# A delta rule's output stage: where its weights are loaded, and what its VectorE does first

**Profile.** The page is one execution under the profiler, slowest core; times in us unless marked ns, Lnnn a source line. Parts: engine busy times, 40 slices in busy tenths (PEclk is TensorE's granted clock), DMA queues, the critical chain, the costliest instruction groups (busy, mean ns, idle before and its releaser), DMA issues. The chain is left out here.

```text
span 1805.5 us, 43958 instructions
## 1 busy us (share of the span) xinstructions
PE 1717.6 (95%) x17222; PEld 1301.9 (72%) x17222; DVE 976.4 (54%) x3148; ACT 635.8 (35%) x1884; POOL 344.7 (19%) x424
## 2 busy tenths in 40 slices
PE   7999999789999799999999998999999889999997
PEld 4777777789998555555555554677777678999996
DVE  4666666466764547676676765566666572111110
ACT  3666676444443100000000001666666641111111
POOL 1111111145564000000000001111111012333332
PEclk7999999999999989999999999999999999999998
DMA  3100101600000100000000000110104125666662
GB/s 116 37 25 26 37 25 39 180 12 4 3 3 4 30 8 1 1 1 1 0 1 1 1 1 24 30 32 25 37 25 155 63 94 162 179 191 173 177 178 60
DMA packets 55545, 97.45 MB, mean 54 GB/s; under 512 B 7888, under 2 KB 32848, under 8 KB 55344
## 3 DMA queue, kind: packets, MB, share of 16 engines
q1 hardware_dynamic: 47856, 85.34, 14.8%
q0 software_dynamic: 7488, 9.32, 3.2%
HBM read 86.25 MB, written 9.31 MB: 53 GB/s over the span
## 5 line engine op out<-in xcount | busy, mean ns | idle before, releaser
L1220 PE MATMUL switch_m_ps<-switch_held_wqkv,switch_xnT 128*128 128x384 f32 x1024 | 362.5, 492 | 0.0
L1220 PEld LDWEIGHTS switch_m_ps<-switch_held_wqkv,switch_xnT 128*128 128x128 f32 x1024 | 190.7, 193 | 137.0 <-issue 47.3
L475 ACT ACTIVATE x_probs<-x_masked,x_negpeak 128x256 f32<-128x256 f32 x512 | 253.4, 498 | 34.8 <-DVE x_negpeak L579 34.7
L579 DVE CUSTOM_DVE_ANT_0 x_masked<-x_score_ps,x_unmask 128x256 f32<-128x256 f32 x512 | 193.6, 417 | 85.5 <-PE x_score_ps L398 85.1
L1382 DVE SCALAR_TENSOR_TENSOR switch_qkv<-switch_m_ps,switch_route,switch_qkv 128x384 f32<-128x384 f32 x240 | 148.2, 618 | 113.4 <-PE switch_m_ps L1220 111.6
L1580 PEld LDWEIGHTS self_out_ps<-self_in_place,moe_held_w 128*128 128x128 f32 x1248 | 146.8, 193 | 2.7 <-DVE self_in_place L1624 0.8
L1580 PE MATMUL self_out_ps<-self_in_place,moe_held_w 128*128 128x128 f32 x1248 | 147.2, 277 | 0.6 <-DVE self_in_place L1624 0.6
L408 PE MATMUL x_turn_ps<-res_ident,x_probs 128*128 128x128 f32 x1024 | 142.2, 276 | 4.4 <-DVE x_probsT L586 4.1
L408 PEld LDWEIGHTS x_turn_ps<-res_ident,x_probs 128*128 128x128 f32 x1024 | 115.7, 143 | 38.1 <-issue 18.1
L1443 DVE SCALAR_TENSOR_TENSOR res_x<-switch_o_ps,switch_route,res_x 128x256 f32<-128x256 f32 x256 | 123.9, 484 | 32.4 <-PE switch_o_ps L1260 25.4
L1615 ACT ACTIVATE self_in_place<-self_out_ps 128x512 f32<-128x512 f32 x78 | 46.6, 597 | 257.3 <-PE self_out_ps L1580 257.3
(11 more groups left out here) (293 smaller groups left out, 2727.8 us busy)
## 6 DMA issues: line engine op xcount, KB each, us to landing
moe_held_w<-in_L_ffn_w SPq DMA_DIRECT2D x39, 1024.0 KB, 5.5
x_ctxT<-in_ctx_T SPq DMA_DIRECT2D x32, 512.0 KB, 3.8
moe_held_w<-in_L_ffn_w SPq DMA_DIRECT2D x1, 8192.0 KB, 27.1
switch_held_wo<-in_L_ffn_o_proj SPq DMA_DIRECT2D x1, 2048.0 KB, 17.8
out<-res_x SPq DMA_DIRECT2D x8, 256.0 KB, 2.5
rows<-self_normed SPq DMA_DIRECT2D x8, 256.0 KB, 2.4
res_x<-in_x SPq DMA_DIRECT2D x2, 896.0 KB, 8.5
moe_held_xs<-rows,moe_held_source POOLq DMA_INDIRECT x39, 2.9
```

Of the source, the lines that this page charges most:

```text
L475: ins = nc.scalar.activation(probs[n][:, j, b, :], masked[n][:, j, b, :], ACT.Exp, bias=negpeak[n][:, j, b:b + 1], scale=-1.0, accum_out=t ...
L579: ins = nc.vector.tensor_tensor_reduce(masked[n][:, j, b, :], score_ps[j][:, b * KEYS:(b + 1) * KEYS], unmask[:, :], 1.0, HUGE, ALU.add, A ...
L1220: mm = nc.tensor.matmul(m_ps[e % M_BANKS][:, 0:3 * FFN_HEAD], xnT[:, u, k, :], wqkv[:, e, k, :], start=k == 0, stop=k == KC - 1)
```

**Timings so far.**

| what | value |
|---|---|
| time, median of 3 runs | 1805.84 us (1801.65 to 1810.05) |
| the profiled execution's own time | 1807.33 us |
| its span in the profile | 1805.5 us |
| mean granted TensorE clock | 0.977 of full speed |
| TensorE matmul busy | 1717.6 us (95%) |
| VectorE busy | 976.4 us (54%) |
| ScalarE busy | 635.8 us (35%) |
| `delta_output`, first to last engine instruction | 591.2 to 625.2 us of the span |

**Reference program.**

```python
def _L0_attn_ref(x, Wq, Wk, Wv, Wb, conv_q_w, conv_k_w, conv_v_w, rms_w, Wo):
    ...
    S, Os = jax.lax.scan(step, S0, (Qc, Kc, Vc, Bc))
    o = Os.transpose(1, 0, 3, 2, 4).reshape(B, L, H, D)
    o = o * jax.lax.rsqrt(jnp.mean(o * o, axis=-1, keepdims=True) + EPS) * rms_w
    o = o.reshape(B, L, P) @ Wo
    ...
x = x + _L0_attn_ref(_layernorm(x, axis=-1), ...)
```

**Modification.**

`wo` and `rms_w` become tiles of `DeltaWeights`, and their two transfers are appended to its ten, with a semaphore of their own. In `delta_output`, SyncE's block goes; VectorE goes from the scales straight to the first pair of tiles, and multiplies `rms_w` into `wo` behind it; TensorE waits for that product ahead of a multiplication by `wo`, and no longer ahead of the first turn. `keep_busy` at the start has 6 multiplications in place of 16.

```diff
@@ class DeltaWeights
+        self.wo, self.rms_w = st.sb("wo", [P, KC, DIM]), st.sb("rms_w", [P, 1])
+        self.loaded, self.for_output = st.sem("loaded"), st.sem("for_output")
...
     def load(self, eng):
...
+        eng.dma_start(self.wo[:], self.a["L0_attn_Wo"].rearrange("(k p) n -> p k n", p=P)).then_inc(self.for_output, 16)
+        eng.dma_start(self.rms_w[:], self.a["L0_attn_rms_w"]).then_inc(self.for_output, 16)
@@ def delta_output(nc, res, w)
-            @block.sync
-            def _(sp):
-                sp.dma_start(wo[:], a["L0_attn_Wo"].rearrange("(k p) n -> p k n", p=P)).then_inc(s_w, 16)
-                sp.dma_start(rms_w[:], a["L0_attn_rms_w"]).then_inc(s_w, 16)
-                sp.wait_ge(s_w, 32)
...
                 def tail(t, p):
+                    pe.wait_ge(s_wo, KC)
                     pe.wait_ge(s_normedT, t + 1)
...
-                keep_busy(nc, res.ident, out_ps[0], 16)
-                pe.wait_ge(s_scale, KC + 1)
+                keep_busy(nc, res.ident, out_ps[0], 6)
                 two_at_a_time(pe, head, tail, tail_first=True)
...
                         ALU.mult).then_inc(s_normed, 1)
+                    if isinstance(u, int) and u == 0:
+                        dve.wait_ge(w.for_output, 32)
+                        for k in range(KC):
+                            nc.vector.tensor_scalar(wo[:, k, :], wo[:, k, :], rms_w[:, 0:1], None,
+                                                    ALU.mult).then_inc(s_wo, 1)
...
                 nc.vector.reciprocal(scale[:], root[:]).then_inc(s_scale, 1)
-                dve.wait_ge(s_w, 32)
-                for k in range(KC):
-                    nc.vector.tensor_scalar(wo[:, k, :], wo[:, k, :], rms_w[:, 0:1], None, ALU.mult).then_inc(s_scale,
-                                                                                                              1)
-                dve.wait_ge(s_scale, KC + 1)
+                dve.wait_ge(s_scale, 1)
                 two_at_a_time(dve, head, tail)
```

More of the change, by code:

```diff
@@ L661, in __init__ @@
         self.root_power = st.sb("root_power", [P, 2 * D_HEADS])
-        self.loaded = st.sem("loaded")
+        self.wo, self.rms_w = st.sb("wo", [P, KC, DIM]), st.sb("rms_w", [P, 1])
+        self.loaded, self.for_output = st.sem("loaded"), st.sem("for_output")
     def load(self, eng):
@@ L970, in _, with delta_output @@
                     dve.wait_ge(s.reduced[l], UNITS)
-def delta_output(nc, res, a):
+def delta_output(nc, res, w):
     with ExitStack() as ctx:
         st = Stage(nc, ctx, "dout")
-        wo, rms_w = st.sb("wo", [P, KC, DIM]), st.sb("rms_w", [P, 1])
+        wo, rms_w = w.wo, w.rms_w
         root, scale = st.sb("root", [P, TILES, D_HEADS]), st.sb("scale", [P, TILES, D_HEADS])
@@ L981, in delta_output @@
         turn_ps, out_ps = ([st.ps(f"{n}{i}") for i in range(2)] for n in ("turn", "out"))
-        s_w, s_mean, s_root, s_scale = (st.sem(n) for n in ("weights", "mean", "root", "scale"))
+        s_mean, s_root, s_scale, s_wo = (st.sem(n) for n in ("mean", "root", "scale", "wo"))
         s_normed, s_turn, s_normedT, s_out, s_x, s_stats = (st.sem(n) for n in ("normed", "turn", "normedT", "out",
@@ L2038, in perceiver @@
                         delta_rule(nc, res, delta, lambda sp: load_switch(sp, res, a) if "s" in stages else None)
-                        delta_output(nc, res, a)
+                        delta_output(nc, res, delta)
                 if "s" in stages:
```

**Outcome.** About level: a run takes 0.17% less time than it did.

The changed kernel took 1801.87 us (median of 20 runs, 1795.73 to 1809.36), against 1805.95 us for the kernel before (20 runs). The ratio is 0.9983 with a 95% interval of 0.9975 to 0.9992, so 3.1 us less (1.4 to 4.5 us): a small gain, clear of noise, and well inside 0.5%. The profiled execution of the changed kernel took 1805.96 us and its span is 1804.1 us, 1.4 us shorter than before.

A forecast was written before the change was run, and what follows sets the result against it. A chain over VectorE in the output stage's first few microseconds was taken to set the end. The first pair's 2.6 us earlier start gave 1805.8 - 2.6 = 1803.2 us, the clock counted as nothing; range 1798.5 to 1807.5 us.

The forecast's parts named there:

- The start of the stage: Output stage: with weights loaded a stage earlier, first pair and first output multiplication come 2.6 us earlier, at 593.4 and 595.5.
- The product off the path: VectorE, output stage: the weights' product, 0.62 us behind the first pair, ends at 594.7, before the output multiplication at 595.5.
- The earlier transfers: Delta rule's loads: the two added transfers stand behind its ten, which do not wait for them; no cost.
- The clock: Output stage, 598 to 602 us: clock expected to fall again, counted as nothing; if it holds, 1.7 us more gained.
- The strongest way to be slower: Output stage, 602 to 625.2 us: clock stays low, up to 17 us more, about 1820 us; slower by over 0.5%: 0.03.

**Why the prediction was right in its time and wrong about the clock.**

The forecast was 1803.2 us within 1798.5 to 1807.5, and a difference of less than 0.5%; measured were 1801.87 us, and 3.1 us less than before (1.4 to 4.5 us) by the ratio of the runs. That the time was met is in part luck: the range would have held a kernel that gained nothing (1805.95 us) as well, and the runs cannot tell the forecast gain of 2.6 us from the 4.28 us that the output stage itself gained.

The main cause of the gain is the wait for the output weights, which had been loaded at the stage's own start and now are loaded a stage earlier. With that load moved alone, and the order of the work left as it was, the output stage (from VectorE's first instruction to GpSimd's first of the next stage) fell from 34.83 to 31.17 us, 3.66 of the 4.28 us that the whole change takes off it; 1.97 us of them are the earlier start that comes with the wait gone (2.00 us), and 1.69 us the clock that no longer fell behind it.

- *The start of the stage.* The forecast was that the first pair of tiles and the first output multiplication come 2.6 us earlier. This held: the pair starts 2.04 us into the stage in place of 4.65, the first output multiplication at 4.13 in place of 6.81 us.
- *The product off the path.* The forecast was that the product of the weights ends before its first use. This held: it starts at 596.54 us and takes 0.61 us, and the multiplication that uses it starts at 598.02 us, held by ScalarE's copy. Compared with the load moved alone, this order, with 6 identity multiplications in place of 16, made the stage 0.62 us shorter.
- *The earlier transfers.* The forecast was that they delay nothing, as the delta rule does not wait for them. Nothing contradicts it: with the load moved alone the delta rule began at 330.5 us of the span, in the kernel before at 330.6 us. The Trainium skill, in "DMA: Bandwidth & Descriptors", section "Rules for kernel authors", advises to issue a transfer early and to wait on its semaphore late. The trace agrees: VectorE's wait was 2.00 us and is none now.
- *The clock: the step that failed.* The prediction read the idle time ahead of the first turn as 1.5 us against 1.78 before, called that "little less, so I expect the clock to fall again and count nothing for it". The idle time is 1.30 us, as the turn came 2.7 us earlier and the identity work took 1.58 us where the forecast had 1.4, and the clock stayed at 1.00 in both traces of the changed kernel. That is worth 1.60 us in this stage (26.42 us behind the first output multiplication in place of 28.02). The prediction had priced it well, at 1.7 us, and put it in the wrong case. No row of the prediction told what the clock does between no idle time and 1.78 us of it, so the choice was a guess. That TensorE's lack of work ahead of the first turn brings the fall was shown from both sides: the kernel before with 22 identity multiplications in place of 16 had 0.67 us of idle time, kept its clock, and its stage took 33.38 us, with the wait still in it; the changed kernel with none of its 6 had 4.20 us, lost the clock, and its stage took 31.98 us. Both edits move the idle time and the amount of identity work together. A fall by chance in each execution does not fit: it came in both traces of the kernel before and in neither of the changed one. But the two traces of the changed kernel count as one case. From 15 to 16 us of the span, ahead of all that was changed, their granted clock was 1.00 and that of the other five traces 0.50. Whether 1.30 us of idle time also keeps the clock in an execution that starts like those five is not shown.
- *The strongest way to be slower*, a clock that stays low through the rest of the stage, did not come. Even with no identity work at all the fall ended after about 3.4 us.

In the Trainium skill's "TensorE: Matmul & The Clock Gate", section "Loop structure matters more than you think", multiplications that each wait long for a transfer run cold. The trace agrees in the direction: the clock was at 0.58 behind the wait for the weights, and at 1.00 without it; but with the wait left in (2.23 us) and TensorE given 22 identity multiplications it was at 1.00 too, so here it was TensorE's idle time and not the wait as such.

So the stage gained 4.28 us, and the kernel 3.1 us by the ratio of its runs, with an interval (1.4 to 4.5 us) that holds both. Whether the whole 4.28 reach the end in each execution is open: in both traces of the changed kernel the cross-attention ahead ended 2.4 us later than in the first trace of the kernel before, with a clock of 0.50 near 322 us, which none of the other five traces has. Two of those five have the very same cross-attention with the same added transfers (the load moved alone, and the change with no identity multiplications), and the delta rule began at 330.5 and 330.6 us there, against 333.0 us. So neither the transfers nor the instructions of that stage explain it by themselves; as the clock's course differs already at 15 us, what differs may lie as early as that, and it stays open.

**What to carry to other kernels.**

A stage that loads its own small weights at its start waits for them to land (2.0 to 2.3 us here), and may pay a second time in the clock of the multiplications behind the wait (1.7 us here). Move the load a stage ahead, or, where that can't be done, let TensorE's filler work reach close to the first real instruction, not merely begin with the stage (1.45 us of 34.83 here). When a change's gain is smaller than the spread of whole runs, measure the stage from its own first instruction to the next stage's first: here two traces of the changed kernel agreed in it to 0.01 us while their whole times differed by 3.3 us, and two of the kernel before to 0.34 us, by their waits of 2.00 and 2.34 us.

**What the runs showed of the hardware that was not expected.**

The granted clock went with a small difference in TensorE's idle time ahead of the first turn of the stage, the transposes of the first normalised tiles. With none (16 identity multiplications, loads moved), 0.67 us (22 of them) and 1.30 us (6 of them, twice) it stayed at 1.00; with 1.78 and 2.12 us (16 of them, kernel before) and 4.20 us (none) it fell to the lower level (0.50, 1.2 GHz), for about 3.4 us. The fall did not come with the idle time but after these transposes: in the kernel before they (596.84 us, 0.63 us) still ran at 1.00, and the output multiplications behind it at 0.58. Each fall cost the stage 1.4 to 1.7 us. The 1.30 us were seen in the changed kernel's two traces alone, whose clock differs from that of the others already at 15 us of the span (1.00 against 0.50), so that the small difference is not shown to decide by itself. What the amount of identity work ahead of the idle time does was not tried apart from it.
